# Weighted rows kept in the gather banks: ScalarE copies the top parts, VectorE subtracts from PSUM

## The edit

The multiply writes its product back into the gather banks. ScalarE copies the rounded bf16 of the product from both banks into SBUF, in one instruction (a second one for the extra tile of batch 5). VectorE waits for that copy and subtracts it from the banks, writing the rest to SBUF. The next gather into the banks now waits for this subtraction, where it waited for the multiply. VectorE no longer waits for the scatter of three batches ago ahead of its multiply; ScalarE does, ahead of its copy. The overflow tile's weighting also writes to the bank, as a `tensor_scalar`. `H_SPLIT` is 1; the branches for 2 are not taken.

```diff
+                @block.scalar
+                def _(act):
...
+                    with act.Fori(0, NGRP) as d:
+                        for b in range(NBATCH):
+                            n = d * NBATCH + b
+                            act.wait_ge(s_done, n + 1)
...
+                                act.wait_ge(m_done, n * H_SPLIT + (h + 1))
+                                m = nc.scalar.copy(as_bank(mp_b[:, b % 3, 0, tiles, :, 1]), bank)
+                                if H_SPLIT == 1 and NTILE[b] > NSRC[b]:
+                                    m = nc.scalar.copy(mp_b[:, b % 3, 0, NSRC[b], :, 1], banks[:, 2 * (b % 2) + 1, NSRC[b] // 2 * D:(NSRC[b] // 2 + 1) * D])
+                                m.then_inc(top_done, 1)
...
-                                dve.wait_ge(s_done, n + 1)
+                                dve.wait_ge(g_done, n + 1)
                                 if e > g:
                                     dve.wait_ge(ov_in[i], t * 16 + 16)
-                                    nc.vector.tensor_tensor(mp[:, r, 0, g, :], ov_rows[:, i, :], wslot[:, bass.ds(at + g, 1)].broadcast_to([P, D]),
+                                    nc.vector.tensor_scalar(banks[:, 2 * (b % 2) + 1, half * D:(half + 1) * D], ov_rows[:, i, :], wslot[:, bass.ds(at + g, 1)], None,
                                                             ALU.mult).then_inc(ov_done, 1)
-                                dve.wait_ge(g_done, n + 1)
-                                nc.vector.tensor_tensor(mp[:, r, 0, 0:g, :].rearrange("p (h t) f -> p h t f", h=2),
-                                                        banks[:, 2 * (b % 2):2 * (b % 2) + 2, 0:half * D].rearrange("p h (t f) -> p h t f", f=D),
...
-                                dve.wait_ge(m_done, n + 3)
...
-                                nc.vector.tensor_tensor(mp[:, r, 1, 0:e, :], mp[:, r, 0, 0:e, :], mp_b[:, r, 0, 0:e, :, 1], ALU.subtract).then_inc(r_done, 1)
...
+                                    nc.vector.tensor_tensor(bank, bank, w, ALU.mult).then_inc(m_done, 1)
+                                for h in range(H_SPLIT):
+                                    tiles, bank = bank_tiles(b, h)
+                                    dve.wait_ge(top_done, n * H_SPLIT + (h + 1))
+                                    m = nc.vector.tensor_tensor(as_bank(mp[:, r, 1, tiles, :]), bank, as_bank(mp_b[:, r, 0, tiles, :, 1]), ALU.subtract)
+                                    if H_SPLIT == 1 and e > g:
+                                        m = nc.vector.tensor_tensor(mp[:, r, 1, g, :], banks[:, 2 * (b % 2) + 1, half * D:(half + 1) * D], mp_b[:, r, 0, g, :, 1], ALU.subtract)
+                                    m.then_inc(r_done, 1)
...
-                        pe.wait_ge(m_done, d * NBATCH + (b + 1))
+                        pe.wait_ge(r_done, (d * NBATCH + (b + 1)) * H_SPLIT)
```

More of the change, by code:

```diff
@@ L1044, in build @@
         MT = max(NTILE)
+        H_SPLIT = 1
         mp = part(MP_AT, 3 * 3 * MT * D).rearrange("p (r c t f) -> p r c t f", r=3, c=3, t=MT)
@@ L1055, in spmm @@
             x_taken, x_resting, x_ready, x_stored = (local(f"mul_{n}") for n in ("x_taken", "x_rest", "x_ready", "x_stored"))
-            slot_seen, ov_seen, g_seen, ov_picked, g_done, s_done, m_done, r_done, lo_done, evac, ov_done = (
-                local(f"mul_{n}") for n in ("slot_seen", "overflow_seen", "gather_seen", "overflow_picked", "gathered", "scattered", "weighted", "rest", "low", "evacuated", "overflow"))
+            top_seen, top_done, slot_seen, ov_seen, g_seen, ov_picked, g_done, s_done, m_done, r_done, lo_done, evac, ov_done = (
+                local(f"mul_{n}") for n in ("top_seen", "top_done", "slot_seen", "overflow_seen", "gather_seen", "overflow_picked", "gathered", "scattered", "weighted", "rest", "low", "evacuated", "overflow"))
             ring_in = [local(f"mul_ring_in{b}") for b in range(NBATCH)]
@@ L1079, in _, with bank_tiles, as_bank @@
                             fetch(d, b)
-                if again:
-                    @block.scalar
-                    def _(act):
+                def bank_tiles(b, h):
+                    n = NTILE[b] - NSRC[b] if h == H_SPLIT - 1 else 0
+                    per = NSRC[b] // 2
+                    if H_SPLIT == 2:
+                        return slice(h * per, h * per + per + n), banks[:, 2 * (b % 2) + h, 0:(per + n) * D].rearrange("p (t f) -> p t f", f=D)
+                    return slice(0, NSRC[b]), banks[:, 2 * (b % 2):2 * (b % 2) + 2, 0:per * D].rearrange("p h (t f) -> p h t f", f=D)
+                def as_bank(v):
+                    return v if H_SPLIT == 2 else v.rearrange("p (h t) f -> p h t f", h=2)
+                @block.scalar
+                def _(act):
+                    if again:
                         for c in range(XCH):
                             nc.scalar.copy(x_raw[:, chunk(c)], accD_raw[:, chunk(c)]).then_inc(x_taken, 1)
+                    with act.Fori(0, NGRP) as d:
+                        for b in range(NBATCH):
+                            n = d * NBATCH + b
+                            act.wait_ge(s_done, n + 1)
+                            act.sem_inc(top_seen, 1)
+                            for h in range(H_SPLIT):
+                                tiles, bank = bank_tiles(b, h)
+                                if NTILE[b] > NSRC[b] and h == H_SPLIT - 1:
+                                    act.wait_ge(ov_done, d + (1 + OVR))
+                                    act.sem_inc(top_seen, 1)
+                                act.wait_ge(m_done, n * H_SPLIT + (h + 1))
[3 more added lines that the diff above has]
+                                m.then_inc(top_done, 1)
                 @block.gpsimd
@@ L1096, in _ @@
                                 n = t * (OVR * NBATCH) + (i * NBATCH + b)
-                                pool.wait_ge(r_done, n + 1)
+                                pool.wait_ge(r_done, n * H_SPLIT + 3 * H_SPLIT)
                                 nc.gpsimd.tensor_tensor(mp[:, b % 3, 2, 0:NTILE[b], :], mp[:, b % 3, 1, 0:NTILE[b], :],
@@ L1126, in _ @@
                     dve.sem_inc(evac, 3)
-                    dve.sem_inc(m_done, 2)
+                    dve.sem_inc(r_done, 2 * H_SPLIT)
                     def turn(t, first):
@@ L1134, in turn @@
                                 half = g // 2
-                                shape = [P, 2, half, D]
                                 at = d * NSB + FIRST_TILE[b]
-                                dve.wait_ge(s_done, n + 1)
+                                dve.wait_ge(g_done, n + 1)
                                 if e > g:
                                     dve.wait_ge(ov_in[i], t * 16 + 16)
-                                    nc.vector.tensor_tensor(mp[:, r, 0, g, :], ov_rows[:, i, :], wslot[:, bass.ds(at + g, 1)].broadcast_to([P, D]),
+                                    nc.vector.tensor_scalar(banks[:, 2 * (b % 2) + 1, half * D:(half + 1) * D], ov_rows[:, i, :], wslot[:, bass.ds(at + g, 1)], None,
@@ L1141, in turn @@
                                                             ALU.mult).then_inc(ov_done, 1)
-                                dve.wait_ge(g_done, n + 1)
-                                nc.vector.tensor_tensor(mp[:, r, 0, 0:g, :].rearrange("p (h t) f -> p h t f", h=2),
-                                                        banks[:, 2 * (b % 2):2 * (b % 2) + 2, 0:half * D].rearrange("p h (t f) -> p h t f", f=D),
-                                                        wslot[:, bass.ds(at, g)].rearrange("p (h t) -> p h t", h=2).unsqueeze(3).broadcast_to(shape),
-                                                        ALU.mult).then_inc(m_done, 1)
@@ L1147, in turn @@
-                                dve.wait_ge(m_done, n + 3)
-                                if e > g:
-                                    dve.wait_ge(ov_done, d + (1 + OVR))
-                                nc.vector.tensor_tensor(mp[:, r, 1, 0:e, :], mp[:, r, 0, 0:e, :], mp_b[:, r, 0, 0:e, :, 1], ALU.subtract).then_inc(r_done, 1)
+                                for h in range(H_SPLIT):
+                                    if H_SPLIT == 2:
+                                        bank = banks[:, 2 * (b % 2) + h, 0:half * D].rearrange("p (t f) -> p t f", f=D)
+                                        w = wslot[:, bass.ds(at + h * half, half)].unsqueeze(2).broadcast_to([P, half, D])
+                                    else:
+                                        bank = banks[:, 2 * (b % 2):2 * (b % 2) + 2, 0:half * D].rearrange("p h (t f) -> p h t f", f=D)
+                                        w = wslot[:, bass.ds(at, g)].rearrange("p (h t) -> p h t", h=2).unsqueeze(3).broadcast_to([P, 2, half, D])
+                                    nc.vector.tensor_tensor(bank, bank, w, ALU.mult).then_inc(m_done, 1)
@@ L1180, in scatter @@
                         n = d * NBATCH + b
-                        pe.wait_ge(r_done, n + 1)
                         pe.wait_ge(lo_done, n + 1)
@@ L1203, in _ @@
```

(2 more changed lines are left out.)

## The computation

```python
def step(f, _):                                   # layer 0, ten times
    msg = f[src] * edge_weight[:, None]
    agg = jax.ops.segment_sum(msg, dst, num_segments=n)
    return (0.9 * agg + 0.1 * feat_0, None)

agg = jax.ops.segment_sum(features[src] * ci[src][:, None], dst, num_segments=n)   # layer 2
agg = jax.ops.segment_sum(h[src] * norm[:, None], dst, num_segments=N) + b         # layer 3
```

## Where the time went without the edit

| what | before |
|---|---|
| time, median of 3 | 11411.27 us (11406.39 to 11417.1) |
| the profiled execution: its time, its span | 11404.38 us, 11402.6 us |
| mean granted TensorE clock | 0.917 |
| busy over the span: PE, DVE, ACT, POOL | 82%, 66%, 18%, 48% |
| the multiply, L1143 | 1800 times, 969 ns mean |
| the subtraction on VectorE, L1150 | 1800 times, 1247 ns mean |
| the subtraction on GpSimd, L1098 | 1800 times, 1517 ns mean |

### Its profile

How to read it: one execution, slowest core, us unless ns; L and a number is a source line. 1 busy time by engine, 2 the same in 40 slices (tenths; PEclk the granted TensorE clock), 3 DMA queues, 4 the chain that set the end, 5 groups by cost and what they waited for, 6 DMA issues and landing times. The chain is left out here.

```text
span 11402.6 us, 548821 instructions
## 1 busy us (share of the span) xinstructions
PE 9325.4 (82%) x240266; PEld 7722.1 (68%) x240266; DVE 7496.4 (66%) x12376; ACT 2066.0 (18%) x3473; POOL 5472.6 (48%) x4254
## 2 busy tenths in 40 slices
PE   5886565778888888888888887899999999958585
PEld 4665565777878778787777876566666666658475
DVE  7999997877878778787787878222222222268377
ACT  2331006920000000000000000333443443300100
POOL 0001881045555555555555555555555555335053
PEclk9998995589999999999999999999999999979597
DMA  3000004577878778787787877111111111048085
GB/s 27 0 0 0 0 0 160 226 261 259 272 259 269 256 255 274 258 268 259 255 270 255 274 259 231 29 20 20 20 20 20 20 20 20 13 154 272 28 265 163
DMA packets 479806, 1690.08 MB, mean 148 GB/s; under 512 B 166486, under 2 KB 227950, under 8 KB 477550
## 3 DMA queue, kind: packets, MB, share of 16 engines
q1 hardware_dynamic: 412926, 1632.87, 43.2%
q0 software_dynamic: 59776, 46.03, 3.0%
q10 hardware_dynamic: 6640, 4.93, 0.2%
HBM read 1521.16 MB, written 157.36 MB: 147 GB/s over the span
## 5 line engine op out<-in xcount | busy, mean ns | idle before, releaser
L1098 POOL TENSOR_TENSOR arena<-arena 128x768 f32<-128x768 f32 (+2 forms) x1800 | 2729.2, 1517 | 2020.2 <-DVE arena L1150 2014.6
L1189 PE MATMUL banks<-arena 32*128 32x144 bf16 x118800 | 2345.0, 228 | 681.5 <-DVE arena L1120 401.6
L1176 PE MATMUL banks<-arena 128*128 128x48 bf16 x58800 | 2534.2, 185 | 0.2 <-issue 0.2
L1189 PEld LDWEIGHTS banks<-arena 32*128 32x128 bf16 x118800 | 1994.6, 94 | 795.6 <-DVE arena L1120 411.1
L1176 PEld LDWEIGHTS banks<-arena 128*128 128x128 fp8e4 x58800 | 2380.0, 97 | 1.0 <-issue 1.0
L1150 DVE TENSOR_TENSOR arena<-arena 128x768 f32<-128x768 f32 (+2 forms) x1800 | 2244.8, 1247 | 83.3
L1176 PE MATMUL banks<-xc,arena 128*128 128x48 bf16 x24500 | 2089.4, 186 | 209.0 <-POOL arena L1091 77.3
L1176 PEld LDWEIGHTS banks<-xc,arena 128*128 128x128 fp8e4 x24500 | 1930.7, 96 | 409.5 <-issue 175.6
L1143 DVE TENSOR_TENSOR arena<-banks,wslot 128x768 f32<-128x768 f32 (+1 forms) x1800 | 1743.5, 969 | 667.1 <-PE banks L1176 664.9
L1369 POOL DMA_INDIRECT f<-node_table,idx x1568 | 1580.4, 1008 | 1209.1 <-ACT idx L1384 761.1
L1451 DVE TENSOR_TENSOR arena<-arena,banks 128x258 f32 x196 | 83.1, 424 | 2035.9 <-PE banks L1508 2035.9
(11 more groups left out here) (312 smaller groups left out, 12189.5 us busy)
## 6 DMA issues: line engine op xcount, KB each, us to landing
arena<-onehots SPq DMA_DIRECT2D x1200, 768.0 KB, 4.6
arena<-onehots SPq DMA_DIRECT2D x300, 864.0 KB, 4.4
arena<-onehots SPq DMA_DIRECT2D x300, 800.0 KB, 4.3
onehots<-arena SPq DMA_DIRECT2D x100, 768.0 KB, 3.2
node_table<-xc SPq DMA_DIRECT2D x11, 2352.0 KB, 17.7
f<-node_table,idx POOLq DMA_INDIRECT x1568, 2.4
onehots<-arena SPq DMA_DIRECT2D x25, 864.0 KB, 3.5
onehots<-arena SPq DMA_DIRECT2D x25, 800.0 KB, 3.4
```

The lines of the kernel that those rows point to most:

```text
L1098: nc.gpsimd.tensor_tensor(mp[:, b % 3, 2, 0:NTILE[b], :], mp[:, b % 3, 1, 0:NTILE[b], :], mp_b[:, b % 3, 1, 0:NTILE[b], :, 1], ALU.subtrac ...
L1176: m = nc.tensor.matmul(to, hot[:, i * P:(i + 1) * P], x_part, start=c == 0, stop=c == 2)
L1189: m = nc.tensor.matmul(banks[:, 4 + q, 0:3 * D], hot[rows, i * P:(i + 1) * P], mp_b[rows, b % 3, :, i, :, 1], start=b == 0 and i == 0, sto ...
```

## Forecast, written ahead of the run

VectorE's chain was taken as the limit: 19.65 us a group against 17.8, so 1.85 us for each of 300 groups, 555 us, about 510 after hiding at hop starts. Forecast 11920 us, 11760 to 12080 in 8 cases of 10.

## On the chip

The edit cost 7.2% of the run time.

| | before | after |
|---|---|---|
| time, median of 8 runs | 11408.83 us (11387.32 to 11417.59) | 12222.41 us (12215.25 to 12234.77) |
| span of the profiled execution | 11402.6 us | 12216.9 us |
| mean granted TensorE clock | 0.917 | 0.888 |

The ratio is 1.0716, with a 95% interval of 1.0705 to 1.0728: the change costs 814 us, 7.2%.

The account below looks back on a forecast made before the run.

Parts of the forecast that it names:

- Direction and mechanism: In the hops, VectorE idles between multiply and subtraction until ScalarE has copied, and becomes the limit; chance of slower 0.93.
- The relief on the subtraction: VectorE's subtraction, with one operand in PSUM and started after GpSimd is done: 0.96 us, against 1.62 us where they meet.
- The late release of the banks costs nothing: In a group, TensorE's gathers and scatters fit below VectorE's chain also with the banks freed later; no cost counted.
- The length of VectorE's own chain: One group on VectorE: four batches of 2.90 us, one of 3.15, batch 5 about 3.8, evacuation 1.1; 19.65 us.
- the hand-overs: Passing from VectorE to ScalarE and back around the copy in each batch: 0.07 us allowed for each of two.
- The batch with the overflow tile: Batch 5 of a group, on VectorE's chain: about 3.8 us.
- The heads of the hops: At the start of each hop other work sets the pace and hides some of the 555 us, leaving about 510 us.
- TensorE's gathers and scatters fit below it: In a group, TensorE's work fits below VectorE's chain of 19.65 us, so that chain becomes the limit.

## Looking back

### Why the prediction was right and wrong

The kernel became slower by 7.2%, 814 us, and the main cause is the round trip that the change puts into VectorE's chain. VectorE stands idle 2018 us over 1800 batches between its multiply and its subtraction, until ScalarE has copied the product. With that wait cut (the copy and the subtraction then read other data in SBUF, in as many columns, and the banks come free about 1 us sooner) the kernel took 10990.9 us, 1231 us less than the changed one; with the copy made twice it took 13572.96 us.

**Direction and mechanism: right.** The forecast said that VectorE, busy 82 us in 100, keeps program order, can't do the next multiply during the copy, and so becomes the limit. The trace shows multiply, copy and subtraction end to end in every batch.

**The relief on the subtraction: right.** It was forecast at 0.96 us where it had been 1.25 us in the mean. It took 0.97. In the kernel before it took 1.59 us where it overlapped GpSimd's subtraction by over 0.2 us (796 times) and 0.98 us elsewhere. In the changed kernel the two never overlapped by that much, so the later start alone would have given the relief there. The Trainium skill, "SBUF — State Buffer", section "SBUF: two separate sides", says that a VectorE operation with two SBUF inputs and a GpSimd operation that reads SBUF lock each other out of a port pair they share. The trace agrees: with one operand in PSUM and the round trip cut, the two overlapped 842 times and the subtraction took 0.99 us.

**The late release of the banks costs nothing: right.** Alone, in the kernel before, it gave 11414.02 us, ratio 0.9995 (0.9986 to 1.0005). The changed kernel releases them later still; with the evacuation and the fetch of the overflow rows made earlier and the release left as late, VectorE waited for no gather past the first three groups of each hop.

**The length of VectorE's own chain: nearly right, and in part by luck, as errors cancel.** A batch was forecast at 2.90 us and took 2.94. The copy of 768 columns took 1.02 us, not 0.80; the hand-overs took less, as the next multiply starts 0.90 us after the subtraction's start where 1.00 was reckoned, and the copy 0.03 us after the multiply's end where 0.07 was. The batch with the overflow tile was put at 3.8 us; it took some 3.3. A group of this chain was forecast at 19.65 us. With the two other waits removed, by an earlier fetch of the overflow rows and an earlier evacuation, it measured 19.25 us, and the kernel 11838.76 us. The heads of the hops hid less than reckoned: 29 us (843 by the groups against the 814 measured), not 45.

**"TensorE's gathers and scatters fit below it", so that VectorE's chain alone is the group: wrong.** This is the step that put the time outside the range: 12222 us, where 11920 was forecast and 12080 was the upper end. A group takes 20.78 us, 1.13 us more than the 19.65 of the sum; 300 times that is 339 us, and the miss is 302. VectorE has waits left beside the round trip. The large one is for the gather of batch 3. That gather stands in TensorE's order behind the first scatter of the group, and that scatter waits for the evacuation, VectorE's adding of the group before to the result. The evacuation now ends 4.04 us after the multiply of batch 1 where it was 3.61, and TensorE idles 2.4 us in the mean ahead of that scatter where it had been 1.4. In 202 of 240 groups the granted clock was mostly 0.5 after that idle time. There the scatter of 72 matmuls took 2.24 us in the mean instead of 1.35, the gather behind it 1.81 instead of 1.38, and the step from batch 2 to batch 3 took 4.25 us instead of 2.94. The weighted mean, 4.04, is 1.1 us above a free step. In the other 38 groups, at full clock, VectorE didn't wait for this gather at all: the longer chain alone would have hidden it, as the forecast had it, and the low clock is what made it stick out.

The path wasn't new, and the trace of before shows it: there the multiply of batch 3 waited for its gather in every group, 1.07 us at full clock (198 groups) and 2.38 us at the low one (42). The sum of busy times was right that TensorE has room, but this path runs from VectorE over TensorE back to VectorE, and it was never added up, nor was the clock that it would find.

The smaller wait is for the overflow rows (94 us in all, 59 groups). It lies beside the first. Moving the evacuation alone took the wait for the gather away and made the kernel slower, 12423.99 us, since the wait for the rows grew to 410 us and the evacuation itself waited 209 us for a scatter. Fetching the rows earlier alone gave 12147.11 us. Only both together gave 11838.76 us.

So of the 814 us, about 411 are the serial chain against what was limiting before, and about 400 (the difference of the ratios 1.0716 and 1.036) are the two other waits: for the gather behind the evacuation, at the lower clock, and for the overflow rows. That the long step goes with the lower clock is shown within one kernel by the two kinds of groups. That the longer pause makes the clock fall is argued from the kernels side by side, by the mean pause ahead of the first scatter and the groups, of 240, with the low clock behind it:

| kernel | pause, us | groups at low clock |
|---|---|---|
| changed, overflow rows and evacuation earlier | 0.3 | 0 |
| changed, round trip cut | 0.6 | 0 |
| before | 1.4 | 42 |
| changed | 2.4 | 202 |
| changed, overflow rows earlier | 2.5 | 238 |
| changed, copy made twice | 3.3 | 240 |

No run held the clock fixed, and why groups with the same pause differ stays open.

### What to carry to other kernels

A copy handed to an idle engine isn't free if the engine that gave it stands still until it is back. Count the hand-over as part of the giver's chain, or give it other work in between. When a chain gets longer, add up each ring that leaves an engine and comes back to it over another one, with the waits and the clock it will find there; busy time below the period doesn't show that such a ring fits. And two waits side by side are only won together: look for the next one before moving the first.

### What the runs showed of the hardware that I had not expected

- ScalarE's copy from f32 to every second bf16 in SBUF took 1025 ns for 768 columns, 1129 for 864 and 218 for 48: about 1.1 ns a column, where copies to whole f32 words took 586 ns for 512 and 1018 for 1024 in the kernel before, 0.84 ns a column. It isn't the reading from PSUM. From SBUF it took longer still, as the run with the round trip cut shows in its groups by shape:

```profile
L1108 ACT CAST arena<-xc 128x768 bf16<-128x768 f32 x1029 | 1104.0, 1073 | 1849.7 <-DVE banks L1174 1835.5 <-PE banks L1221 14.1
...
L1096 ACT COPY xc<-arena 128x672 f32<-128x672 f32 x56 | 37.3, 747 | 57.8 <-PEq L171 57.8
```

  The Trainium skill, "ScalarE: Activation LUTs", section "What ACT_TABLE_LOAD costs", gives 186 ns and 0.833 ns a column for an ACTIVATE with immediate scale and bias, an estimate of 826 ns for 768 columns. The f32 copy of 672 columns agrees (746 by it, 747 measured). This copy doesn't, and the measurement decides. A copy of 1024 columns from PSUM to dense fp8 took 1037 ns in the changed kernel, so a narrow output doesn't slow every copy. The stride of the output was not tried apart.

- The kernel with the round trip cut was faster than the kernel before, by 3.7%, with nearly the same instructions on VectorE and ScalarE's copies on top. A subtraction that reads one operand from PSUM wasn't held up by GpSimd: 0.99 us where they overlapped, for 1.59 us with both operands in SBUF. That this relief is what made the kernel faster was not tried by itself.
